# The late expert tiles of a graph and mixture-of-experts kernel: 33 tiles of 256 rows become 25 of 256 rows and 9 of 128

**Trace summary.** How to read it: one execution, slowest core, us unless ns; L and a number is a source line. 1 busy time by engine, 2 the same in 40 slices (tenths; PEclk the granted TensorE clock), 3 DMA queues, 4 the chain that set the end, 5 groups by cost and what they waited for, 6 DMA issues and landing times.

```text
span 969.6 us, 24953 instructions
## 1 busy us (share of the span) xinstructions
PE 910.2 (94%) x8452; PEld 810.9 (84%) x8453; DVE 734.2 (76%) x1526; ACT 625.4 (64%) x834; POOL 314.8 (32%) x239
## 2 busy tenths in 40 slices
PE   0689999999999999999996998999999999999995
PEld 0478888888888888888885897999898999899994
DVE  5889999999999999999987755555556655555553
ACT  4799999999999999999962333443334433444331
POOL 1000001305022050310505554555445554555433
PEclk9899999999999999999998999999999999999998
DMA  9636568687877877688719943233222332233222
GB/s 340 238 113 231 202 195 269 156 296 194 276 254 186 292 211 268 220 220 284 215 65 341 256 69 57 45 49 52 51 43 44 49 53 48 43 49 49 54 33 33
DMA packets 63452, 148.93 MB, mean 154 GB/s; under 512 B 13872, under 2 KB 40752, under 8 KB 53552
## 3 DMA queue, kind: packets, MB, share of 16 engines
q1 hardware_dynamic: 46304, 127.54, 41.4%
q0 software_dynamic: 17104, 20.85, 13.1%
HBM read 116.25 MB, written 32.11 MB: 153 GB/s over the span
## 4 chain that ended last, share of the span: by engine, by line
PE 81%; DVE 7%; DMA 4%; ACT 3%; issue 3%; POOL 2%; SPq 1%; POOLq 0%; DVEq 0%; ACTq 0%
PE PS L1162 10%; PE PS L1155 10%; PE PS L1173 10%; PE PS L1143 10%; PE PS L1314 6%; PE PS L1280 6%; PE PS L1316 6%; PE PS L1282 6%; PE PS L1281 6%; PE PS L1315 6%; PE PS L1296 2%; DMA W<-w_split 1%; DMA W<-adj_u 1%; PE PS L1201 1%; DVE W L796 1%
## 5 line engine op out<-in xcount | busy, mean ns | idle before, releaser
L694 ACT ACTIVATE R<-PS,b 128x256 f32<-128x256 f32 x312 | 130.8, 470 | 254.6 <-PE PS L1282 254.1
L520 POOL DMA_INDIRECT out<-stage,dest x78 | 139.9, 1794 | 173.3 <-DVE stage L1033 137.2
L483 POOL DMA_INDIRECT table<-entry,slots x64 | 90.8, 1419 | 270.5 <-DVE slots L920 253.4
L1280 PE MATMUL PS<-R,W 128*128 128x256 f16 x624 | 170.1, 273 | 3.4 <-issue 2.2
L1314 PE MATMUL PS<-W,R 128*128 x624 | 170.1, 273 | 0.7 <-DVE R L1004 0.4
L1281 PE MATMUL PS<-R,W 128*128 128x256 f16 x624 | 170.1, 273 | 0.0
L1315 PE MATMUL PS<-W,R 128*128 x624 | 170.1, 273 | 0.0
L1282 PE MATMUL PS<-R,W 128*128 128x256 f16 x624 | 170.1, 273 | 0.0
L1316 PE MATMUL PS<-W,R 128*128 x624 | 170.1, 273 | 0.0
L796 DVE SCALAR_TENSOR_TENSOR W<-W 128x2048 f16<-128x2048 f32 x64 | 145.7, 2283 | 4.5 <-ACT W L588 4.2
L577 ACT ACTIVATE W<-W 128x2048 bf16<-128x2048 f32 x64 | 121.7, 1902 | 11.3 <-DMA W<-adj_u 11.2
(11 more groups left out here) (158 smaller groups left out, 1322.3 us busy)
## 6 DMA issues: line engine op xcount, KB each, us to landing
W<-adj_u SPq DMA_DIRECT2D x64, 1024.0 KB, 8.0
stage<-w_all SPq DMA_DIRECT2D x32, 512.0 KB, 5.0
W<-w_split SPq DMA_DIRECT2D x12, 1024.0 KB, 13.0
w_split<-stage_h SPq DMA_DIRECT2D x24, 256.0 KB, 3.2
w_split<-stage_l SPq DMA_DIRECT2D x24, 256.0 KB, 3.4
W<-x SPq DMA_DIRECT2D x4, 1024.0 KB, 10.5
x1t<-x SPq DMA_DIRECT2D x16, 256.0 KB, 2.8
xn_rows<-xnt_hl SPq DMA_DIRECT2D x16, 256.0 KB, 6.9
```

The lines of the kernel that those rows point to most:

```text
L520: pool.indirect_dma_start(out, bass.IndirectOffsetOnAxis(dest[b][:, s:s + 1], 0), y_out[b][:, s, :], None, compute_op=ALU.add).then_inc(y_ ...
L1280: pe.matmul(o, w1h, x_high, start=(c == 0), stop=False)
```

**Old kernel.**

- median of 3 runs: 972.63 us (972.53 to 973.0)
- profiled execution, time: 971.38 us
- its span: 969.6 us
- TensorE matmul (PE) busy: 910.2 us, 94%
- VectorE (DVE) busy: 734.2 us, 76%
- ScalarE (ACT) busy: 625.4 us, 64%
- GpSimd (POOL) busy: 314.8 us, 32%
- chain that ended last, PE's share: 81%
- granted TensorE clock, mean: 0.989

**Reference program.**

```python
# x [4096, 256], adj [4096, 4096]; LN is a layer norm without weights
x = x + edge_mean(LN(x), adj)     # inc = adj + row-normalised mask; inc @ cur / rowsum(inc)
t = LN(x)                         # 4096 tokens of width 256
p = softmax(t @ router_w.T)       # 8 experts
w, idx = top_k(p, 2); w = w / (sum(w) + 1e-9)
h = relu(einsum('lc,efc->lef', t, w1_all) + b1_all)   # 256 -> 1024
y = einsum('lef,ecf->lec', h, w2_all) + b2_all        # 1024 -> 256
x = x + sum_k(y[idx_k] * w_k)
```

**Modification.** The first six tiles stay. Of the late ones, 25 cover whole tiles of 256 entries and 9 cover 128 entries. The small ones take the odd last half of each expert's list and, when there are more than 25 whole tiles, the halves of those. A new function on VectorE, `single_tiles`, computes expert and row of the small tiles after the other late ones. TensorE, ScalarE, VectorE and GpSimd run the small tiles unrolled behind their loops, with half the columns in `hidden`, `h_parts` and relu, half the turns, and one of the two row groups in `second`, `outputs`, gather and put. The split of the last tile's result over two banks is gone.

```diff
 TT = 256
 SUB = TT // P
-TILES = (K * N + (TT - 1) * E) // TT
+EARLY = 6
+HALVES = (K * N - EARLY * TT) // P + E - 1
+SINGLES = E + 1
+PAIRS = EARLY + (HALVES - SINGLES) // 2
+TILES = PAIRS + SINGLES
 EROWS = N
-ROWS = E * EROWS + (TILES - E) * TT
+ROWS = E * EROWS + (TILES - E - 1) * TT
 PADQ = ROWS // P
 HE = 2
 MATS = DC * DFF
 EW = 4 * MATS
 CH = MATS // 2
 LAST = (TILES - 1) // 2
+PAIR_LAST = PAIRS // 2
...
+        def rows_of(j):
+
+            return P if isinstance(j, int) and j >= PAIRS else TT
+
+        def gathered(j):
+
+            m, b = (j // 2, j % 2) if isinstance(j, int) else (None, None)
+            if m is None:
+                return None
+            if j < 4:
+                return 16 * SUB
+            pairs = (PAIRS - b + 1) // 2 - 1
+            return 16 * (SUB * min(m, pairs) + max(0, m - pairs))
+
+        def puts_before(j):
+
+            if isinstance(j, int):
+                return 16 * (SUB * min(j, PAIRS) + max(0, j - PAIRS))
+            return 16 * SUB * j
...
+            def load_single_list(j):
+                m, b = divmod(j, 2)
+                row = sp.value_load(tile_row[0:1, j:j + 1], min_val=0, max_val=ROWS - P)
+                sp.wait_ge(listed_in[b], 16 * m)
+                sp.dma_start(listed[:, j, 0, :], table[bass.ds(row, P), :]).then_inc(listed_in[b], 16)
...
+            sp.wait_ge(tiles_ready, 6)
+            for j in range(PAIRS, TILES):
+                load_single_list(j)
...
             def put(m, b):
                 j = 2 * m + b
-                waits_apart(pool, (y_ready, j + 1), (y_put, 16 * SUB * j))
-                for s in range(SUB):
-                    if isinstance(m, int) and m == LAST:
-                        pool.wait_ge(y_ready, j + 1 + s)
+                waits_apart(pool, (y_ready, j + 1), (y_put, puts_before(j)))
+                for s in range(rows_of(j) // P):
                     pool.indirect_dma_start(out, bass.IndirectOffsetOnAxis(dest[b][:, s:s + 1], 0),
                                             y_out[b][:, s, :], None, compute_op=ALU.add
...
-            with pool.Fori(4, LAST) as m:
+            with pool.Fori(4, PAIR_LAST) as m:
                 step(m)
-            put(LAST - 2, 0)
-            gather(LAST, 0)
-            put(LAST - 2, 1)
-            put(LAST - 1, 0)
-            put(LAST - 1, 1)
-            put(LAST, 0)
+            for m in range(PAIR_LAST, LAST + 1):
+                step(m)
+            for m in range(LAST - 1, LAST + 1):
+                put(m, 0)
+                put(m, 1)
...
+                n = rows_of(j)
                 e = act.value_load(tile_expert[0:1, bass.ds(j, 1)], min_val=0, max_val=E - 1)
                 for q in range(4):
                     wait(act, h1_ready, 4 * j + q + 1)
                     wait(act, hl_ready, 4 * j + q - 3)
                     for f in range(2 * q, 2 * q + 2):
-                        ins = act.activation(h32[:, f * TT:(f + 1) * TT],
-                                             h1[q][:, (f % 2) * TT:(f % 2 + 1) * TT], ACT.Relu,
+                        ins = act.activation(h32[:, f * n:(f + 1) * n],
+                                             h1[q][:, (f % 2) * n:(f % 2 + 1) * n], ACT.Relu,
                                              scale=H_UP / (W_UP * CUR_UP), bias=b1[:, bass.ds(e * FC + f, 1)])
...
-                then(dve.tensor_scalar(nt_i[:, :], nt_f[:, :], 1.0, TT - 1.0, ALU.max, ALU.add))
-                then(dve.tensor_scalar(nt_i[:, :], nt_i[:, :], TT.bit_length() - 1, None, ALU.arith_shift_right))
+                then(dve.tensor_scalar(nt_i[:, :], nt_f[:, :], P - 1.0, None, ALU.add))
+                then(dve.tensor_scalar(nt_i[:, :], nt_i[:, :], P.bit_length() - 1, None, ALU.arith_shift_right))
+                count_step(dve.memset(halves[:, E:E + 1], 0.0))
+                count_step(dve.tensor_copy(halves[:, 0:E], nt_i[:, :]))
+                then(dve.tensor_scalar(odd_i[:, :], nt_i[:, :], 1, None, ALU.bitwise_and))
+                then(dve.tensor_scalar(nt_i[:, :], nt_i[:, :], 1, None, ALU.arith_shift_right))
+                count_step(dve.tensor_copy(odd_f[:, :], odd_i[:, :]))
                 then(dve.tensor_copy(nt_f[:, :], nt_i[:, :]))
                 then(dve.tensor_tensor(scan[0][:, 4:4 + E], nt_f[:, :], taken[:, 0:E], ALU.subtract))
                 then(dve.scalar_tensor_tensor(jump[:, :], nt_f[:, :], -float(TT), jump0[:, :], ALU.mult, ALU.add))
                 run_ends()
-                find_tiles(slice(EARLY, TILES), TILES - EARLY, past, pj, row0)
+                find_tiles(slice(EARLY, PAIRS), PAIRS - EARLY, past, pj, row0)
+
+            def single_tiles():
...
+                dve.wait_ge(tiles_ready, 4)
+                pair_ends = until[:, 4:4 + E]
+                then(dve.tensor_copy(pair_ends, ends))
+                then(dve.tensor_copy(scan[0][:, 4:4 + E], odd_f[:, :]))
+                run_ends()
+                then(dve.tensor_copy(odd_ends[:, :], ends))
+                then(dve.tensor_scalar(k, ti[:, 0:SINGLES], odd_ends[0:1, E - 1:E], None, ALU.subtract))
+                count_step(dve.tensor_scalar(is_odd, k, 0.0, None, ALU.is_lt))
+                then(dve.tensor_scalar(excess_i, k, 0.0, None, ALU.max))
...
+                then(dve.tensor_tensor(past1, by_slot(pair), by_expert(pair_ends[0:1, :]), ALU.is_ge))
+                then(dve.tensor_tensor(pj1, past1, by_expert(jump[0:1, :]), ALU.mult))
+                count_step(dve.tensor_reduce(exp_p, past1, AX, ALU.add))
+                then(dve.tensor_reduce(excess, pj1, AX, ALU.add))
+                then(dve.tensor_tensor(row_p, row_p, excess, ALU.add))
...
+                then(dve.tensor_tensor(exp_p, exp_p, exp_o, ALU.add))
+                dve.tensor_scalar(tile_expert[:, tiles], exp_p, float(E - 1), None, ALU.min).then_inc(tiles_ready, 1)
+                dve.tensor_tensor(tile_row[:, tiles], row_p, row_o, ALU.add).then_inc(tiles_ready, 1)
+                dve.wait_ge(tiles_ready, 6)
...
+                n = 2 * rows_of(j)
                 wait(dve, yp_ready, j - 1)
                 for q in range(4):
-                    s = slice(q * 512, (q + 1) * 512)
+                    s = slice(q * n, (q + 1) * n)
...
-            def outputs(m, b, banks=None):
+            def outputs(m, b):
                 j = 2 * m + b
                 e = dve.value_load(tile_expert[0:1, bass.ds(j, 1)], min_val=0, max_val=E - 1)
-                wait(dve, y_put, 16 * SUB * (j - 1))
+                wait(dve, y_put, puts_before(j - 1))
+                bank = early_yp if isinstance(j, int) and j < EARLY else yp[b]
+                if rows_of(j) == P:
+                    dve.tensor_copy(dest[b][:, 0:1], listed[:, j, 0:1, 0])
+                    dve.tensor_copy(gate[b][:, 0:1], listed[:, j, 0:1, 1].bitcast(F32)).then_inc(y_step, 1)
+                    wait(dve, yp_ready, j + 1)
+                    dve.scalar_tensor_tensor(y32[b][:, 0, :], bank[:, 0:D], 1 / (H_UP * W_UP),
+                                             b2[:, bass.ds(e, 1), :].rearrange("p a d -> p (a d)"),
+                                             ALU.mult, ALU.add).then_inc(y_step, 1)
+                    dve.wait_ge(y_step, 2 * (j + 1))
+                    dve.tensor_scalar(y_out[b][:, 0, :], y32[b][:, 0, :], gate[b][:, 0:1], None,
+                                      ALU.mult).then_inc(y_ready, 1)
+                    return
...
+            single_tiles()
+            with dve.Fori(3, PAIR_LAST - 1) as m:
                 step(m, 0)
                 step(m, 1)
-            step(LAST - 1, 0)
-            step(LAST - 1, 1, more_tokens=False)
-            step(LAST, 0, more_tokens=False)
-            outputs(LAST, 0, banks=last_yp)
+            for m in range(PAIR_LAST - 1, LAST + 1):
+                for b in range(2):
+                    step(m, b, more_tokens=m < LAST)
+            outputs(LAST, 1)
...
-                        o = h1[q][:, (f % 2) * TT:(f % 2 + 1) * TT]
+                        o = h1[q][:, (f % 2) * n:(f % 2 + 1) * n]
                         for c in range(DC):
-                            x_high, x_low = (xs[b][:, (h * DC + c) * TT:(h * DC + c + 1) * TT]
+                            x_high, x_low = (xs[b][:, (h * DC + c) * n:(h * DC + c + 1) * n]
...
-            def second(m, b, banks=None):
+            def second(m, b):
                 j = 2 * m + b
+                n = rows_of(j)
                 e = pe.value_load(tile_expert[0:1, bass.ds(j, 1)], min_val=0, max_val=E - 1)
                 early = isinstance(j, int) and j < EARLY
                 bank = early_yp if early else yp[b]
                 wait(pe, y_ready, j if early else j - 1)
-                for s in range(SUB):
+                for s in range(n // P):
                     for f in range(FC):
                         if s == 0 and f % 2 == 0:
                             wait(pe, hl_ready, 4 * j + f // 2 + 1)
-                        fs = slice(f * TT + s * P, f * TT + (s + 1) * P)
```

(114 more changed lines are left out.)

**Estimate beforehand.** TensorE was taken to bound the expert stage: eight full tiles fewer save 87.4 us, nine small ones add 49.3 us. The 38 us saved, less about 3 us for risks, gave 937.5 us, range 932 to 950 us.

**Outcome.** Faster: a run takes 1.8% less time than it did.

The changed kernel takes 954.47 us (median of four runs, 953.57 to 955.6) against 972.67 us (972.53 to 973.0): a ratio of 0.9817, 95% interval 0.9803 to 0.9831. It is shorter by 18.2 us, 1.8%, which is clear of the noise; at a threshold of 2% it counts as the same, to which the forecast had given a chance of 0.01. A gain of 35 us was forecast, and the time lies 4.5 us above the range.

The account below looks back on a forecast made before the run.

Parts of the forecast that it names:

- TensorE bounds the expert stage: Expert stage: TensorE's matmuls follow without a gap, a full tile costs 10.92 us, and eight fewer save 87.4 us.
- A small tile costs 5.48 us: Small tiles on TensorE: hidden 2.64 us at 55 ns per matmul, second 2.62, turns 0.22; nine cost 49.3 us.
- register-addressed weights that may not keep 55 ns: Risk in hidden of the small tiles: 10 ns more per matmul would give back 4.3 us.
- PE does not idle between hidden and second: Small tiles on TensorE: 5.48 us summed from hidden, second and turns alone, with no term for idle time.
- the sum of the forecast, 38.1 us off the old time: Expert stage: 87.4 us removed with eight full tiles against 49.3 us added by nine small ones, saving 38.1 us.
- the 3 us that it took off for risks: Whole kernel: about 3 us of the 38 us gain was expected to be given back.
- Held at the weight loads: Small tiles: weight loads and engine handovers keep each near 10.92 us, nine cost 98.3 us; 988 us total, slower chance 0.03.
- VectorE, the thirty new small steps: VectorE should follow at 5.5 us per small tile; some thirty tiny new steps, 5 us once, should mostly hide.
- the chained puts: Puts of small tiles: with one DMA each is free after about 4.8 us, under 5.48, so they should hold.
- The tail: End of the kernel: should change by about a microsecond either way.

**Why the forecast was wrong in the small tiles.**

The forecast was faster, 972.63 to 937.5 us; measured were 954.47 us, about half of the gain. Point by point:

- *TensorE bounds the expert stage, a full tile costs 10.92 us, and eight of them go, 87.4 us.* Right: from the first matmul of tile 31 to the last of the program the eight full tiles took 86.9 us.
- *A small tile costs 5.48 us, its 48 matmuls of 128 columns following one another at 55 ns as the turns do.* This step failed: a small tile cost 8.05 us, nine of them 72.5 us in place of 49.3. It took TensorE's pace from matmuls whose addresses are constants. Those of hidden read their weights at an address held in a register, the expert's, and the program has one register instruction per new address, two per three matmuls. With a third one added, most matmuls started 125 ns after the last, 375 ns per three; with two, three matmuls took 250 ns; with none, 167 ns. So the instruction stream needs 250 ns per three, and in a full tile that is hidden under 3 x 109 = 327 ns of matmul. With 128 columns the three take 167 ns, and the stream sets the pace. The forecast had named the risk (register-addressed weights that may not keep 55 ns), but priced it at 10 ns per matmul, 4.3 us in all; hidden's matmuls took 84 ns each on average, 36.3 us in nine tiles in place of 23.8, so it was 12.5 us.
- *PE does not idle between hidden and second.* The sum had no term for such idle time, and this failed too: the other 10.7 of the 23.2 us lie ahead of second and of hidden, where the program loads the expert's number into a register, and 7.9 us of them are idle time of PE, 0.3 to 0.7 us at a time. In the full tiles the stream runs far enough ahead to hide the loads; the first 27 small matmuls still ran at 55 ns on that lead. With constant weight addresses and the loads kept, the gaps vanished but for one (933.47 us); with the loads moved ahead and the addresses kept they went too, but the kernel took 949.74 us.

The main cause of the measured outcome is thus: eight full tiles less, nine small tiles more, on an engine whose instruction stream, not whose array, paces the small ones. With nothing but the weight addresses of the small tiles made constant the kernel took 933.47 us, 21.0 us less than the changed kernel, with a tile at about 5.5 us; with the loads gone as well it took 932.85 us. So the sum of the forecast, 38.1 us off the old time, holds once the address instructions are gone, and the 3 us that it took off for risks were far too few while they are there.

Half the columns did not halve the stream. A small tile has as many of these register instructions as a full one, 32 in hidden and 16 in second; at 125 ns that is 6.0 us (an estimate from the three paces above), and from the third on a small tile took 8.2 to 8.4 us, the rest being the two loads and what goes with them. Under a full tile's 10.92 us this does not show.

- *Held at the weight loads, up to a full tile's 10.92 us each and 988 us in all*, was the forecast's way to slower. The small tiles were held, but not by the loads. The Trainium skill, TensorE: Matmul & The Clock Gate, section Back-to-back issue gap, puts a sustained stream of weight load and 128-column matmul at about 81 ns per matmul, close to the 83 ns seen here. The run with constant addresses disagrees with that as a limit: 48 such pairs at 56 ns each, tile after tile. So the 83 ns were not this limit.
- The Trainium skill, Perfetto Trace Analysis, section Sequencer Loop, says that an engine's sequencer pushes the engine's instructions into a queue and starts executing control instructions in its microcode. The traces fit that if a register instruction counts among the latter: a lead of 27 matmuls, and then 125 ns for each register instruction.
- *VectorE, the thirty new small steps, the chained puts.* Right: tile 31 began 0.85 us earlier than before, so the new steps did not show, and with constant addresses a tile took 5.52 us with no wait for VectorE or a put, and one of 0.3 us for a gather in all nine. The tail gave 2.8 us where about a microsecond either way was allowed: from the start of the last put to the end it took 4.9 us in place of 7.8, with one DMA in place of two.

**What to carry to other kernels.**

Before halving the columns of a matmul stream, count what else stands in its instruction stream: a register-addressed operand that is free under 256 columns can set the pace under 128. Take the pace for the estimate from an instruction with the same kind of address, not just the same shape. A gap at a fixed place in every group of matmuls, and a fast start that fades, pointed to the stream here and not to the array; and a releaser that the waits view names can be a bystander.

**What the runs showed of the hardware that was not expected.**

- A register instruction ahead of a weight load, together with the load that reads its result, cost 125 ns of TensorE's stream, more than a whole matmul of 256 columns (109 ns), whether two or three stood among three matmuls (250 and 375 ns). Which of the two takes the time is open.
- In the run that loaded the nine experts ahead, the nine register loads and the next tile's own in a row stopped PE for 5.31 us, about 0.53 us each (an estimate; what hid behind the matmuls before is not in it). The Trainium skill, DMA: Bandwidth & Descriptors, section Latency and other measured facts, gives such a load a floor of about 600 ns; the trace is near that and does not settle it.
- Behind that stop the 256-column matmuls ran at 214 ns in place of 109 for 3.2 us (860.85 to 864.02): the granted clock was 0.50, its lower level, 1.2 GHz. It also fell in the run that gave each of hidden's three matmuls an address of its own, to a mean of 0.83 from 890 to 900 us; ahead of that PE had run small tiles with matmuls 125 ns apart and an idle 0.5 us. It cost little there: a second at the lower clock took 4.3 us to the next hidden in place of 3.25, but that hidden then took 5.1 in place of 6.3, as if the stream had got ahead meanwhile. In the changed kernel the clock read 1.00 in each 10 us from 860 to 940 us. Busy and clock table of the run with the third address (stretch, its length; PE, PEld, DVE, ACT, POOL busy; granted clock, DMA share, GB/s):

```profile
890.00:900.00 10.00, 9.43 (x74) 7.02 (x73) 3.77 (x12) 2.41 (x8) 1.02 (x1) 0.83 0.16 28
```
